# Recurrent block of a language-model tower: from a loop over pairs of units to a written-out pipeline over single units

### Which function is being tuned?

```
x1 = h + layernorm(h)
z  = layernorm(layernorm(h)) ; v = z @ W_in.T + b_in      # 128 channels: 64 for the state, 64 for the gate
A  = conv5(v[:64]) @ [B_re, B_im] * gamma                 # causal taps and input matrix folded into three weights
s[t] = lambda * s[t-1] + A[t]     (complex, per sequence) # done as rotate, real scan, rotate back
y  = Re(C s) * gelu(v[64:])
h1 = y @ W_out.T + b_out + x1                             # stored: ybuf
x2 = layernorm(h1) ; logits = x2 @ gate_w                 # x2 stored: xrows, and kept by channels: x2T
```

### What was edited?

The block handles one unit per step, in twelve steps written out for eight units. Step n works on unit n (a), n-1 (b), n-2 (c), n-3 (d) and n-4 (e), each at another stage; tokens of the next unit are transposed at the end of PE's step. PSUM is divided by purpose: banks 0 and 1 for tiles by tokens, x2 transposed and logits, 2 and 3 for the normed tiles and W_in, 4 and 5 for the input matmuls, 6 and 7 for states and output. PE transposes the input from hT itself (copy hx dropped), and the logits are taken from x2T (copy x2c dropped). The final norm moves from DVE to ACT, as eight activations per unit. x2 has a buffer of its own, x1 has three. The diff, cut to its core:

```diff
-        hx = s.sb("hx", [P, 2, UNIT])
...
-        x1 = s.sb("x1", [P, 2, UT, C])
-        z = s.sb("z", [P, 2, UT, C])
-        zT = hx
-        V2 = s.sb("V2", [P, 2, UB, W])
+        x1 = s.sb("x1", [P, 3, UT, C])
+        z = s.sb("z", [P, UT, C])
+        zT = s.sb("zT", [P, UNIT])
+        V2 = s.sb("V2", [P, UB, W])
...
-        o = s.sb("o", [S_ + 1, 2, UNIT])
+        o = s.sb("o", [S_ + 1, UNIT])
...
+        x2 = s.sb("x2", [P, 2, UT, C])
...
-        x2 = tb
-        x2c = s.sb("x2c", [P, 2, UNIT])
-        ps = s.pb("ps", [P, 2, 4, 512])
...
+        LAST = NU + 4
...
+            for n in range(NU):
+                sp.wait_ge(S["h1"], n + 1)
+                sp.dma_start(rows(ybuf, n), ho[:, n % 2, :, :]).then_inc(s_sy[n % 2], 16)
+                sp.wait_ge(S["x2"], n + 1)
+                sp.dma_start(rows(xrows[:, 0:C], n), x2[:, n % 2, :, :]).then_inc(s_sx[n % 2], 16)
...
-            def copy_input(j):
-                for u in range(2):
-                    if after_first(j):
-                        wait_alone(act, S["win"][u], j, s_tick)
-                    act.activation(hx[:, u, :], hT[:, bass.ds(j * 2 * UNIT + u * UNIT, UNIT)], ACT.Copy)\
-                        .then_inc(S["hx"][u], 1)
...
+            def by_tokens(n):
+                if there(n):
+                    act.wait_ge(S["T1"], n + 1)
+                    if n >= 2:
+                        act.wait_ge(S["z"], n - 1)
+                    act.activation(flat(htk[:, n % 2, :, :]), bank(0), ACT.Copy).then_inc(S["htk"], 1)
...
+            def norm_by_channels(n):
+                if there(n):
+                    act.wait_ge(S["Tz"], n + 1)
+                    if n >= 1:
+                        act.wait_ge(S["win"], n)
+                    act.activation(zT[:, :], bank(2), ACT.Copy).then_inc(S["zT"], 1)
+            def with_norm(n):
+                if there(n):
+                    act.wait_ge(S["rs"], n + 1)
+                    if n >= 3:
+                        act.wait_ge(S["h1"], n - 2)
+                    for t in range(UT):
+                        last = act.activation(x1[:, n % 3, t, :], htk[:, n % 2, t, :], ACT.Identity,
+                                              scale=r1[:, n % 2, t:t + 1], bias=nb1[:, n % 2, t:t + 1])
+                    last.then_inc(S["x1"], 1)
...
+            def gate(n):
+                if there(n):
+                    if n >= 2:
+                        act.wait_ge(S["o"], n - 1)
+                    act.activation(gx[:, n % 2, :], bank(2, slice(S_, P)), ACT.Gelu, bias=w["bin"][S_:P, 0:1])\
+                        .then_inc(S["gx"], 1)
...
+            def deviations2(n):
+                if there(n):
+                    act.wait_ge(S["bn2"], n + 1)
+                    act.activation(rb[:, n % 2, :], ba2[:, n % 2, :, 1], ACT.Sqrt, bias=eps[:, 0:1])\
+                        .then_inc(S["sd2"], 1)
+            def output_norm(n):
+                if there(n):
+                    act.wait_ge(S["rb"], n + 1)
+                    if n >= 2:
+                        act.wait_ge(S["T2"], n - 1)
+                        act.wait_ge(s_sx[n % 2], 16 * (n // 2))
+                    for t in range(UT):
+                        last = act.activation(x2[:, n % 2, t, :], ho[:, n % 2, t, :], ACT.Identity,
+                                              scale=rb[:, n % 2, t:t + 1], bias=nb2[:, n % 2, t:t + 1])
+                    last.then_inc(S["x2"], 1)
+            def step(a, b, d, e):
+                by_tokens(a)
+                norm_by_channels(b)
+                with_norm(b)
+                deviations1(a)
+                widened(b)
+                output_channels(e)
+                gate(b)
+                deviations2(d)
+                output_norm(d)
+            act.wait_ge(s_eps, 1)
+            act.wait_ge(s_pad, 2)
+            for n in range(LAST):
+                step(n, n - 1, n - 3, n - 4)
...
+            for n in range(NU):
+                pool.wait_ge(S["t"], n + 1)
+                pool.tensor_tensor(uu[:, n % 2, :], ta[:, n % 2, :], tb[:, n % 2, :], ALU.add).then_inc(S["u"], 1)
+                pool.wait_ge(S["scan"], n + 1)
+                pool.tensor_tensor(seqs(tb[:, n % 2, :]), seqs(uu[:, n % 2, :]), bc(w["sin"][:, :], 1, UB), ALU.mult)\
+                    .then_inc(S["q"], 1)
...
+            def rotate(n):
+                if there(n):
+                    dve.wait_ge(S["A"], n + 1)
+                    if n >= 2:
+                        dve.wait_ge(S["y"], n - 1)
...
+            def scan(n):
+                if there(n):
+                    dve.wait_ge(S["u"], n + 1)
+                    dve.tensor_tensor_scan(uu[:, n % 2, :], w["decay"][:, :], uu[:, n % 2, :], 0.0, ALU.mult, ALU.add)\
+                        .then_inc(S["scan"], 1)
+            def rotate_back(n):
+                if there(n):
+                    dve.wait_ge(S["scan"], n + 1)
+                    dve.tensor_tensor(seqs(ta[:, n % 2, :]), seqs(uu[:, n % 2, :]), bc(w["cos"][:, :], 1, UB), ALU.mult)\
+                        .then_inc(S["p"], 1)
...
+            def gated(n):
+                if there(n):
+                    dve.wait_ge(S["y"], n + 1)
+                    dve.wait_ge(S["gx"], n + 1)
+                    if n >= 1:
+                        dve.wait_ge(S["wo"], n)
+                    dve.tensor_tensor(o[0:S_, :], bank(6, slice(0, S_)), gx[:, n % 2, :], ALU.mult).then_inc(S["o"], 1)
+            def output(n):
+                if there(n):
+                    dve.wait_ge(S["wo"], n + 1)
+                    dve.wait_ge(S["x1"], n + 1)
+                    if n >= 2:
+                        dve.wait_ge(S["x2"], n - 1)
+                        dve.wait_ge(s_sy[n % 2], 16 * (n // 2))
+                    dve.tensor_tensor(flat(ho[:, n % 2, :, :]), bank(6), flat(x1[:, n % 3, :, :]), ALU.add)\
+                        .then_inc(S["h1"], 1)
...
+            def logits(n):
+                if there(n):
+                    dve.wait_ge(S["lg"], n + 1)
+                    dve.tensor_copy(lg[:, n * UT:(n + 1) * UT, :],
+                                    ps[:, 0, 0:UT * E0].rearrange("p (t e) -> p t e", e=E0)).then_inc(S["lgc"], 1)
+            def step(a, c, d, e):
+                rotate(c)
+                input_stats(a)
+                gated(d)
+                scan(c)
+                input_factors(a)
+                output(d)
+                rotate_back(c)
+                output_factors(d)
+                input_norm(a)
+                logits(e)
+            for n in range(LAST):
+                step(n, n - 2, n - 3, n - 4)
...
+            def by_tokens(n):
+                if there(n):
+                    if n >= 1:
+                        pe.wait_ge(S["htk"], n)
+                    if there(n - 5):
+                        pe.wait_ge(S["lgc"], n - 4)
+                    transposes(0, lambda t: tiles(hT, n * UT + t), S["T1"])
...
+            def inputs(n):
+                if there(n):
+                    pe.wait_ge(S["V2"], n + 1)
+                    if n >= 1:
+                        pe.wait_ge(S["t"], n)
...
+            def states(n):
+                if there(n):
+                    pe.wait_ge(S["p"], n + 1)
+                    pe.wait_ge(S["q"], n + 1)
+                    if n >= 1:
+                        pe.wait_ge(S["h1"], n)
+                    for c in range(2):
+                        pe.matmul(ps[0:S_, 6 + c, :], w["cp"][:, :], ta[:, n % 2, halves(c)], start=True, stop=False)
+                        last = pe.matmul(ps[0:S_, 6 + c, :], w["cq"][:, :], tb[:, n % 2, halves(c)],
+                                         start=False, stop=True)
+                    last.then_inc(S["y"], 1)
+            def outputs(n):
+                if there(n):
+                    pe.wait_ge(S["o"], n + 1)
+                    for t in range(UT):
+                        last = pe.matmul(tile(6, t), tiles(o[:, :], t), w["wout"][:, :], start=True, stop=True)
+                    last.then_inc(S["wo"], 1)
+            def output_channels(n):
+                if there(n):
+                    pe.wait_ge(S["x2"], n + 1)
+                    pe.wait_ge(S["htk"], min(n + 5, NU))
+                    if n >= 1:
+                        pe.wait_ge(S["lgc"], n)
+                    transposes(0, lambda t: x2[:, n % 2, t, :], S["T2"])
+            def logits(n):
+                if there(n):
+                    pe.wait_ge(S["x2T"], n + 1)
+                    for t in range(UT):
+                        last = pe.matmul(ps[:, 0, t * E0:(t + 1) * E0], tiles(x2T, n * UT + t), w["gate"][:, :],
+                                         start=True, stop=True)
+                    last.then_inc(S["lg"], 1)
+            def step(a, b, d, e):
+                norm_by_channels(b)
+                states(d)
+                widen(b)
+                output_channels(e)
+                outputs(d)
+                logits(e)
+                inputs(b)
```

(145 more changed lines are left out.)

137 lines of the change are left out of this document (53 added, 84 removed).

### What did one profiled run look like?

How to read it: one execution, slowest core, us unless ns; L and a number is a source line. 1 busy time by engine, 2 the same in 40 slices (tenths; PEclk the granted TensorE clock), 3 DMA queues, 4 the chain that set the end, 5 groups by cost and what they waited for, 6 DMA issues and landing times. The chain is left out here.

```text
span 1944.9 us, 23959 instructions
## 1 busy us (share of the span) xinstructions
PE 1429.9 (74%) x7660; PEld 1040.0 (53%) x7660; DVE 1117.6 (57%) x2402; ACT 767.4 (39%) x1454; POOL 1035.3 (53%) x764
## 2 busy tenths in 40 slices
PE   2369999999956766658559988378775229999991
PEld 2247667666642434335436665277765207776671
DVE  3368888888816568579843333378897403333331
ACT  0036666666644542322333332235443213433330
POOL 6638888888851001100026887100544746877775
PEclk9669999999987878769769999599988559999996
DMA  8895000000000110120024554201121225555545
GB/s 70 49 159 100 0 0 0 0 0 0 0 1 0 44 44 13 39 57 1 0 66 84 93 89 66 49 11 44 62 61 42 67 74 84 84 80 85 88 61 111
DMA packets 171880, 96.23 MB, mean 49 GB/s; under 512 B 40162, under 2 KB 164323, under 8 KB 171747
## 3 DMA queue, kind: packets, MB, share of 16 engines
q0 software_dynamic: 40448, 32.60, 14.5%
q1 hardware_dynamic: 131362, 62.76, 14.1%
HBM read 46.02 MB, written 53.49 MB: 51 GB/s over the span
## 5 line engine op out<-in xcount | busy, mean ns | idle before, releaser
L340 DVE SCALAR_TENSOR_TENSOR cnx_y<-top_hT,tok_cw,cnx_y 128x1012 f32<-128x1012 f32 (+2 forms) x192 | 282.6, 1472 | 31.9 <-issue 24.1
L2267 POOL DMA_INDIRECT ybuf<-mo_yo,mo_ids x160 | 249.0, 1556 | 95.7 <-issue 48.3
L1784 POOL DMA_INDIRECT table<-att_rows,att_sloti x128 | 128.6, 1005 | 223.4 <-DVE att_rows L1997 185.6
L2281 ACT ACTIVATE mo_hs<-mo_psh,mo_b 128x512 f32<-128x512 f32 x160 | 109.9, 687 | 187.2 <-PE mo_psh L2333 187.2
L1414 POOL DMA_INDIRECT moe_xg<-xrows,top_idx x64 | 62.3, 973 | 178.5 <-POOLq L42 155.3
L2333 PE MATMUL mo_psh<-mo_xT,mo_w 128*128 128x512 f32 x320 | 146.9, 602 | 8.9 <-DVE mo_gw L2290 5.7
L2344 PE MATMUL mo_pso<-mo_w,mo_hs 128*128 128x128 f32 x1280 | 149.6, 275 | 1.4 <-DVE mo_yo L2301 1.4
L2344 PEld LDWEIGHTS mo_pso<-mo_w,mo_hs 128*128 128x128 f32 x1280 | 146.2, 192 | 2.1 <-DVE mo_yo L2301 1.6
L2297 DVE TENSOR_TENSOR mo_yo<-mo_pso,mo_b 128x512 f32<-128x512 f32 x40 | 27.7, 692 | 181.3 <-DMA ybuf<-mo_yo,mo_ids 151.0
L467 PE MATMUL cnx_pswide<-cnx_yn,cnx_w1c 128*128 128x512 f32 x256 | 124.1, 607 | 2.9 <-ACT cnx_gl L399 2.0
L434 POOL TENSOR_TENSOR cnx_w2s<-tok_w,cnx_gs 128x512 f32<-128x512 f32 x64 | 106.1, 1677 | 28.6 <-DVE cnx_gs L359 28.6
(11 more groups left out here) (407 smaller groups left out, 3271.1 us busy)
## 6 DMA issues: line engine op xcount, KB each, us to landing
table<-cnx_empty SPq DMA_DIRECT2D x8, 1370.0 KB, 23.6
mo_xg<-table SPq DMA_DIRECT2D x40, 274.0 KB, 3.1
moe_w<-L_ffn_w_dram SPq DMA_DIRECT2D x32, 256.0 KB, 3.1
ybuf<-lru_ho SPq DMA_DIRECT2D x8, 512.0 KB, 3.9
xrows<-lru_tb SPq DMA_DIRECT2D x8, 512.0 KB, 4.0
att_h<-ybuf SPq DMA_DIRECT2D x8, 512.0 KB, 4.9
ybuf<-att_h SPq DMA_DIRECT2D x8, 512.0 KB, 3.2
mo_w<-L_ffn_W_dram SPq DMA_DIRECT2D x16, 256.0 KB, 3.2
```

Source lines behind the costliest of these rows:

```text
L340: last = dve.scalar_tensor_tensor(dst[:, :, a:b], src[:, :, a + o:b + o], w["cw"][:, i.l, t:t + 1], dst[:, :, a:b], ALU.mult, ALU.add)
L1784: pool.indirect_dma_start(table, bass.IndirectOffsetOnAxis(ap=sloti[:, m % 2, q, t:t + 1], axis=0), rows_out[:, m % 2, t, :], None).then_i ...
L2267: pool.indirect_dma_start(ybuf2, bass.IndirectOffsetOnAxis(ap=ids[:, i, t:t + 1], axis=0), yo[:, p.u, t, :], None, compute_op=ALU.add).the ...
L2281: act.activation(hs[:, p.u, m, :], psh[:, m, :], ACT.Gelu, bias=b1[:, p.e, m:m + 1])\
```

### How fast was the old version?

| | |
|---|---|
| time, median of three | 1942.25 us |
| profiled execution | 1946.61 us, span 1944.9 us |
| PE busy, whole span | 1429.9 us (74%) |
| DVE busy, whole span | 1117.6 us (57%) |
| ACT busy, whole span | 767.4 us (39%) |
| granted PE clock, mean | 0.872 of full speed |
| recurrent block, first bn_stats of DVE to last copy of logits | 578.86 to 840.90 us |

### Faster or slower?

The edit saved 3.1% of the run time.

The kernel after takes 1881.47 us (median of four runs, 1880.31 to 1887.43), against 1943.23 us for the kernel before in the runs that it was compared with. The ratio is 0.9687, 95% interval 0.9663 to 0.9711: some 62 us less.

A forecast was written before the change was run, and what follows sets the result against it. In the recurrent block the busiest engine, PE, was to set the period: 120 us for five steps, 45 filling, 58 draining, 223 against 262; 39, 8 and 1 us made 48 less, so 1894 us, range 1872 to 1916.

The forecast's parts named there:

- the place: The recurrent block, 262 us for eight units, a serial part with barriers: what it saves the whole kernel should save.
- the main mechanism: Recurrent block: stages of different units side by side end DVE's 14 to 16 us wait each round; the busiest engine paces.
- A unit's period: Full steps of the block: PE's 22 us of work plus 2 us of bubbles, 24 us a unit, 120 us for five.
- The 8 us set apart for clock and contention together: Recurrent block: denser PE work may raise its clock above 0.76, and the rotation back leaves POOL's product: 8 us less.
- Filling and draining: Steps at the block's start and end, engines having part of the work: 45 us for three and 58 for four.
- the 9 us taken off beside them: Recurrent block, beyond its 223 us of steps: 8 us for PE's clock and the rotation back, 1 us for dropped copies.
- The dropped copies: Copies on ACT that the change drops: worth 1 us at the start.
- The final norm on ACT: Recurrent block: the norm takes about 2 us a unit off DVE; ACT, with 11.5 us a unit, has room.
- The contention: The 3.41 us rotation back on DVE, which ran beside POOL's product, is parted from it; within 8 us shared with PE's clock.
- The other side: Recurrent block: single buffers, banks and five lags chain waits over 29 us a step; block 270 us or more; slower: 0.03.

### Why was the prediction right, and where it missed?

The prediction was 1894 us, and 1881.5 us were measured. It had the direction, the place and the main mechanism, and it undersized the gain: 48 us against 62.

**The main cause.** In the kernel before, both units of a pair went through the same stage at once, so that in each round PE and DVE took turns: DVE stood 66.0 us in all waiting for the input matmuls, PE was idle 83 of 262 us and ran at a mean clock of 0.75. The kernel after has four or five units at different stages in one step, each stage a step (a lag) or more behind the one ahead of it, so that either engine has another unit's work in hand: DVE's wait fell to 21.4 us, PE's idle time to 33 us. That the gain needs this spread over steps is shown by taking out the last of the lags: x2 was then transposed, copied and turned into logits in the step that makes it, ahead of the input matmuls. That kernel took 1990.9 us, 109 us more than the 1881.5 of the kernel after and more than the whole gain, with each step 37.6 us long in place of 20.2, though instructions, banks and buffers were the same. Up to some 50 of the 109 us are, by an estimate from DVE's waits in its trace (59.8 us ahead of six rotations, 9.3 in the kernel after), the place of the input matmuls on PE behind x2's chain, and not the lag itself. Without them it would still stand near the kernel before; no run shows this. With the old loop written out and nothing else changed the kernel took 1945.5 us against 1943.7 for the original, so the removal of the loop is no cause. With the input matmuls freed of the copies of x2 within the paired loop it took 1956.6 us: the wait ahead of the rotation fell from 16.3 to 10.6 us, but DVE met waits of 1.3, 2.0 and 7.4 us elsewhere. That edit added dependences of its own, so it does not show what the old one cost. The parting of the PSUM banks and the single units were not tested by themselves; the kernel with the last lag taken out had both and gained nothing.

**A unit's period: the mis-sized term.** The prediction took PE's 22 us of work a unit from the old clock of 0.76 and added 2 us of bubbles: 24 us a step, 120 for five. The five steps took 102.7 us (621.67 to 724.39), 20.5 us each. PE's work in the two fastest is 19.5 us at a clock of 0.92, over the last four of the five it is 20.1 us a step at 0.88, and the bubble is 0.7 us. The 8 us set apart for clock and contention together cover less than half of that 17. Work measured at a low clock, on an engine that is idle a third of the time, is not its work once it is kept fed. The Trainium skill, "TensorE: Matmul & The Clock Gate", section "What's actually happening", puts it as "the default state is throttled, and activity releases the throttle"; the trace agrees in the main, at 0.75 over the old block with PE 68% busy and 0.88 over the full steps with PE 96% busy. But two of those steps show 0.92 and two 0.84 with the same busy share. Ahead of one of the two PE had been idle for 2.3 us; why the other is slow stays open.

**Filling and draining.** These were estimated at 45 and 58 us and took 41.8 (579.89 to 621.67) and 56.2 us (724.39 to 780.57). Both came within 3.2 us, but the prediction gave no working for them, so nothing here tells skill from luck. In all, the predicted block was 214 us (223 less 8 and 1) and the measured one 200.7: 17.3 us too much for the five steps, 3.2 for filling and 1.8 for draining, less the 9 us taken off beside them.

**The dropped copies: the step that failed.** The prediction called the two copies that the change drops, of the input and of the transposed x2, work of ACT, worth 1 us at the start. With both put back the kernel took 1903.6 us, 22 more; with the input copy alone 1885.6 us, whose interval overlaps that of 1881.5. The second copy of the transposed x2, put back, stands between two pieces of PE's work, its transposition and the logits, which are written into the bank that the copies read. And PE was full: its wait ahead of the logits grew from 0.71 to 1.63 us a step, and its work over the block from 167.6 to 178.5 us at a mean clock of 0.80 in place of 0.83. That the wait lowered the clock is the likeliest reading, not a shown one. This miss lies within that of the period, it does not come on top. ACT's spare time was the wrong thing to look at; the question was who waits for that copy.

**The final norm on ACT.** The prediction had 2 us a unit off DVE and room on ACT. Eight norms of 2.14 us are 17.1 us of DVE's 23.0 us less work; with the norm put back on DVE the kernel took 1890.4 us, 9 us more. That step held.

**The contention: half right.** The rotation back is the product of the scanned state with the cosines, on DVE; the prediction said that it would be parted from POOL's product with the sines. It was: 3.41 us became 1.19, 17.7 us in all. But the product of POOL then met the 128x8 product that makes the bias of the input norm, which went from 0.17 to 2.21 us in six of its eight uses, 12.3 us in all. Of the 17.7 us, 5.4 were left.

**The other side.** The chain of waits that the prediction named as its danger, a step of over 29 us through single buffers and banks, did not arise with five lags: the longest full step was 21.9 us. With the last lag taken out a step of 37.6 us did come, but from another chain than the one named: norm, transposition, copy and logits of x2, with the input matmuls behind them.

### What carries over to other kernels?

When two engines take turns with neither full, try giving each of them a different unit's stage in one step before cutting single dependences: here the whole change saved 62 us, and the one cut that was tried in the paired loop lost 13. Without its last lag the step went from 20.2 to 37.6 us, of which up to some 10 are, by the estimate above, the order of work on PE: put work that is ready ahead of work that must wait. With the pacing engine as full as here, 96% of a step, price a copy on a spare engine by who waits for it, not by the spare engine's load; and scale PE's measured work by the clock that it will be granted when fed.

### What did the runs show of the hardware?

In these traces a DVE instruction with two inputs in SBUF that starts behind POOL's product is held up until that product ends, even one of 128x8. Timeline of the kernel after, first POOL's sum beside DVE's statistics, then POOL's product beside the small one of DVE:

```profile
686.25 1.65 DVE L871 BATCH_NORM_STATS2 lru_bs<-lru_htk 128x6 f32<-128x128 f32 x8
686.29 2.35 POOL L862 TENSOR_TENSOR lru_uu<-lru_ta,lru_tb 128x1024 f32<-128x1024 f32 x1 [12.17 <-DVE lru_tb L913]
...
691.99 2.35 POOL L864 TENSOR_TENSOR lru_tb<-lru_uu,rec_sin 128x1024 f32<-128x1024 f32 x1 [3.34 <-DVE lru_uu L919]
692.15 2.21 DVE L888 SCALAR_TENSOR_TENSOR lru_nb<-lru_ba,lru_r 128x8 f32<-128x8 f32 x1
```

The 128x8 product starts 0.16 us behind POOL's and ends with it (694.36 and 694.34 us); its fellow that meets no POOL work takes 0.17 us. In the kernel before, whose row for POOL is this, the 128x1024 product of DVE (754.63 us) started 0.02 us behind POOL's and took 3.41 us, that is POOL's 2.34 and some 1.1 of its own:

```profile
754.61 2.34 POOL L864 TENSOR_TENSOR lru_tb<-lru_uu,rec_sin 128x1024 f32<-128x1024 f32 x1 [5.60 <-DVE lru_uu L925]
```

DVE's bn_stats, with one input, took 1.65 us beside POOL's sum, as elsewhere. The Trainium skill, "SBUF — State Buffer", section "Who interferes with whom", says that a DVE instruction with two SBUF inputs contends with a GpSimd instruction that reads SBUF, and that one with at most one SBUF input, outside the two-port modes, does not: the trace agrees on both. In the kernel before, a scan with two inputs that started 0.47 us behind POOL's sum took 4.01 us, 2.28 elsewhere. The prediction did not expect that the hold-up would move to the next such instruction in DVE's order, where an instruction of 0.17 us lost 2.04 us, nearly the 2.22 that the large product had lost.

The second is what short waits on a full PE came with: 7 us of added idle time in the block came with 11 us of added busy time for the same matmuls (clock 0.83 to 0.80 over the block). In the kernel without the last lag, PE's idle time in a step grew from 0.7 to 12.3 us, and its busy time by 5.8 us (0.92 to 0.68). The kernel after has a like place. The first row below is its input matmuls in the last step that has no logits yet (granted clock 1.00), the last row those of the next step (0.78), behind a wait of 0.71 us and the logits:

```profile
631.83 6.00 PE L1019 MATMUL lru_ps<-lru_V,rec_bcw 128*128 128x512 f32 x12 [0.68 <-ACT lru_V L803]
...
652.66 1.96 PE L1055 MATMUL lru_ps<-rec_gate,top_x2T 128*128 128x16 f32 x16 [0.71 <-ACT top_x2T L816]
654.46 7.63 PE L1019 MATMUL lru_ps<-lru_V,rec_bcw 128*128 128x512 f32 x12
```

Whether the wait or the small logits matmuls ahead of them make the 1.6 us was not tested.
